# A two-stage token tower on one core: Q and K weights stored head-innermost, stacks filled by three transfers, units, maxima and routing spread anew over sixteen slots

## The chip, the cores and the metric

One core of one Trainium2 chip runs the whole program in one launch. The metric is device time in microseconds (us), lower is better; the time shown for a kernel is the median of its runs. A profile is of one further execution. The engines are PE (matrix multiply), DVE (VectorE), ACT (ScalarE), POOL (GpSimd) and SP (the queue that issues most DMAs). Each works through its own list of instructions in order, and waits on semaphores where it needs another's result.

## The reference, cut to what matters

Sixteen batches of 512 tokens, a hidden width of 512, 16 heads of 32.

```python
x = emb_table[sequences] * sqrt(128) + posenc          # 128 channels, transposed to [channel, token]
xc = conv1d(x, conv_w, causal, 3 taps) + conv_b
h  = concat([x, ext(x, spos0), xc, ext(xc, spos1)])     # ext: softmax over channels, then a 128x128 product
z  = layernorm(h)
q, k, v = z @ Wq.T + bq, z @ Wk.T + bk, z @ Wv.T + bv   # 16 heads of 32
attn = softmax(q k^T / sqrt(32)) v
h  = h + attn @ Wout.T + bout
xf = layernorm(layernorm(h)) * gamma + beta
cluster = argmax(sign(xf) @ cluster_sigs.T)             # 8 clusters of 8 tiles
tile    = argmax of sign(xf) @ tile_sigs.T in cluster   # 64 tiles of 8 channels
x_slice = xf[the tile's 8 channels]                     # min and max per tile over all tokens
out = h + layernorm(h) + spline(x_slice, tile's min and max, tables) put at the 8 channels
```

The per-tile minima and maxima run over all batches, so the spline part comes after the last batch, as a final stage.

## The kernel before, in words

**Batches and slots.** A batch of attention is 4 groups (g) of 4 heads, and a group has 4 key tiles (kt) of 128 keys. The program is a loop over batches, each of 16 slots: slot t works on group t // 4 and key tile t % 4. In every slot PE does four score products `S0` to `S3` (L668, one for each head, keys by queries), ACT their exponentials (L893), and PE the product with V of the slot before (`PV`, L691). POOL adds probability tiles in pairs (`presum`, L1317, at kt = 0 and kt = 2), PE sums these over keys with a matrix of ones (`SUM`, L701, in slots of kt = 1 and 3).

**Maxima.** The exponential needs the row maximum of a query's scores. So for the next group PE also computes the scores with queries as rows (`M` steps, L659, 16 per group), DVE takes the maximum of each (L1112), and at the start of a slot of kt = 3 DVE turns the 16 columns of maxima into a negated high part and a rest (`shift`, L1097, L1099). PE transposes them (unit `MT`, L642), ACT copies the result (L832), and SP writes it as two extra rows into the stack of Q (`shift_rows`, L503). `S0` of the next group waits for these rows.

**Units.** Everything else that PE does is cut into units, and the table `UNITS` says in which slot each stands and for which batch (offset 0, or 1 or 2 ahead, or -1). `Q0..Q3`, `K0..K3`, `V0..V3` are projections, each of 4 parts of 3 matmuls; `OUT0..OUT3` the output product; `ZT0..ZT3` transpose the normalised input; `EX, CONV, SEL0T, XCT, EXT0, SEL1T, EXT1` make the input of a batch two ahead. All units write one of two PSUM banks in turn (`BANK`, by their place in `ORDER`); a unit waits until the one before it in its bank is read (`wait_bank`). `order_of_slots` writes out each slot's order of steps: S, M, PV, parts of units, and `E` steps, at which ACT, DVE and SP read a unit's result. All engines follow this one order, each doing its own part of it.

**Stacks.** Q and K are held as fp32r in a high and a low part. A group's stack has 32 rows of high part twice and 32 of low part, for each of 4 heads side by side (`q_stack`, `k_stack`, three groups in a ring). ACT writes the high part of a projection (L824), DVE the low one (L980), with the 4 heads of 32 channels below one another in 128 partitions. SP moves them (`to_stack`): four transfers of one head each for the high part, four for the low part, then it waits until the high ones have landed and copies the 32 rows once more.

```python
for i in range(HG):
    sp.dma_start(stack[0:DH, at, i, :], hi[DH * i:DH * (i + 1), :]).then_inc(stack_hi, 16)
...
sp.wait_ge(stack_hi, 64 * (k + 1))
apart(sp, sync_carrier)
sp.dma_start(stack[again:again + DH, at, :, :], stack[0:DH, at, :, :]).then_inc(stack_in, 16)
```

**Softmax sums.** The sums go by SP too: `norm_gather` (L508, a slot of kt = 2) brings them into 128 partitions, DVE inverts them (L1116, in the same slot), `norm_spill` and `norm_spread` (L512, L516, kt = 3) spread them again, and DVE multiplies (L1122, kt = 0).

**After attention.** The input of a batch was written to memory (`spill`), and is loaded again at slot 15 (L567). POOL adds the output bias (L1329, slot 1); DVE adds each `OUT` and takes its statistics; POOL makes LayerNorm's coefficients for two rows of 128 tokens at a time, a pair (`ln2`, slots 7 and 11); ACT normalises (L860, L864, slots 8 and 13), POOL applies gamma and beta (`affine`, L1300, L1302, slots 9 and 13), ACT takes signs (L870, slots 10 and 15), DVE routes (`route`, 10 steps, slots 11 and 0), POOL masks (L1308, slots 11 and 1), DVE picks slices and updates the tiles' extremes (`pick`, 12 steps, slots 12 and 2). DVE puts one routing step between any two S, M or U steps of its slot. LayerNorm 1 of the next batch: DVE's statistics in slots 15 and 1, POOL in slot 3 (`ln1`), ACT's normalising in slots 5 and 6 (`z_tiles`, L779).

## Time and profile before

| | |
|---|---|
| median of 3 runs | 2673.17 us (2666.32 to 2679.2) |
| profiled execution | 2669.6 us, span 2667.8 us, mean granted clock 0.884 |
| PE busy | 2129.6 us, 80% |
| DVE, POOL, ACT busy | 1461.0, 1304.2 and 1106.0 us (55%, 49%, 41%) |
| first score product of a batch, first and last batch | 100.8 us and 2306.1 us after the start |
| end of the routing, start of the final stage | 2502.3 us |

PE's busy time counts matmuls that overlap, so 80% is not a measure of how near PE is to its best. The granted clock is the share of the full 2.4 GHz that PE was given; it has two levels here, 1.0 and 0.5. The times in the rows below are us from the start of the span, and a slot is taken from one `S0` to the next.

### The profile page before, as it was taken

To read this page: it belongs to the slowest core of one execution; us is meant where nothing else is said; L and a number is where in the kernel's file an instruction comes from. 1 tells how busy PE (TensorE), PEld (TensorE's weight loads), DVE (VectorE), ACT (ScalarE), POOL (GpSimd) and SP (SyncE) were. 2 spreads that over 40 slices of the span, in tenths; PEclk is the share of its full clock that TensorE was granted. 3 is DMA by queue.
4 is the path that set the end of the run, shared out by engine and by line. 5 is a ranking of instruction groups with operands and counts; after the bars stand their busy time and mean duration, and the time that the engine had idled before them with its cause. 6 is when DMAs were issued, how large, how long until landed. Compare 5 with 4: busy or idle time off the path is not lost.

```text
span 2667.8 us, 35844 instructions
## 1 busy us (share of the span) xinstructions
PE 2129.6 (80%) x9004; PEld 1177.4 (44%) x9004; DVE 1461.0 (55%) x2825; ACT 1106.0 (41%) x2100; POOL 1304.2 (49%) x1604
## 2 busy tenths in 40 slices
PE   4889888888988888888888888888888888895490
PEld 2545444444444444444444454444444444441370
DVE  4445564655655564555555555655565555654580
ACT  3344444544444444444443444444453444342200
POOL 1234454454445454464446454454455454455377
PEclk7989998998988999898989999888999899897555
DMA  3323232323223231323223232323323232221022
GB/s 115 88 65 85 65 86 51 96 61 80 73 65 86 69 85 50 95 69 75 75 69 83 66 87 56 86 68 77 77 68 85 61 89 60 69 57 32 16 2 2
DMA packets 132082, 182.82 MB, mean 69 GB/s; under 512 B 55696, under 2 KB 58640, under 8 KB 127760
## 3 DMA queue, kind: packets, MB, share of 16 engines
q1 hardware_dynamic: 120592, 175.83, 25.5%
q0 software_dynamic: 11264, 4.46, 1.6%
q8 instruction: 83, 1.36, 0.2%
q14 instruction: 143, 1.17, 0.1%
HBM read 43.60 MB, written 34.34 MB: 29 GB/s over the span
## 4 chain that ended last, share of the span: by engine, by line
PE 56%; SPq 12%; issue 9%; DVE 7%; ACT 7%; POOL 5%; DMA 4%; ACTq 0%; DVEq 0%; POOLq 0%
PE ps_u L587 16%; PE ps_u L638 9%; PE ps_m L659 8%; PE ps_t L668 7%; PE ps_v L691 6%; SPq L494 4%; PE ps_s L701 4%; SPq L491 4%; POOL out_h L1359 3%; DMA q_stack<-shift_t 2%; DMA rc<-recip 2%; ACT xf L860 2%; ACT emb L787 1%; PE ps_u L623 1%; PE ps_u L581 1%
## 5 line engine op out<-in xcount | busy, mean ns | idle before, releaser
L893 ACT ACTIVATE prob<-ps_t 128x512 f32<-128x512 f32 x1024 | 587.0, 598 | 976.5 <-PE ps_t L668 942.8
L1112 DVE TENSOR_REDUCE row_max<-ps_m 128x1 f32<-128x512 f32 x1024 | 697.3, 687 | 531.4 <-PE ps_m L659 527.6
L1317 POOL TENSOR_TENSOR prob<-prob 128x512 f32<-128x512 f32 x512 | 640.2, 1277 | 504.9 <-ACT prob L893 250.8
L668 PE MATMUL ps_t<-q_stack,k_stack 98*128 98x512 f32 x1024 | 486.1, 486 | 120.3 <-DMA q_stack<-shift_t 101.3
L659 PE MATMUL ps_m<-k_stack,q_stack 96*128 96x512 f32 x1024 | 499.4, 488 | 46.2 <-DVE row_max L1112 38.1
L638 PE MATMUL ps_u<-wo,attn_t 128*128 128x512 f32 x512 | 290.3, 671 | 89.1 <-DVE z_t_lo L976 67.5
L659 PEld LDWEIGHTS ps_m<-k_stack,q_stack 96*128 96x128 f32 x1024 | 203.2, 198 | 298.6 <-issue 145.5
L668 PEld LDWEIGHTS ps_t<-q_stack,k_stack 98*128 98x128 f32 x1024 | 204.6, 200 | 226.6 <-DMA q_stack<-shift_t 114.3
L691 PE MATMUL ps_v<-prob,v 128*32 128x512 f32 x2048 | 296.0, 651 | 0.0
L638 PEld LDWEIGHTS ps_u<-wo,attn_t 128*128 128x128 f32 x512 | 105.4, 214 | 179.9 <-issue 89.8
L1300 POOL TENSOR_TENSOR xf<-xf,gamma 128x512 f32<-128x512 f32 x64 | 81.5, 1273 | 203.2 <-ACT xf L860 203.2
L701 PE MATMUL ps_s<-prob,ones 128*32 128x512 f32 x1024 | 159.0, 675 | 0.8 <-POOL prob L1317 0.8
L980 DVE SCALAR_TENSOR_TENSOR qk_lo<-ps_u,bqk,qk_hi 128x512 fp32r<-128x512 f32 x128 | 95.5, 746 | 108.4 <-ACT qk_hi L824 108.1
L1359 POOL DMA_INDIRECT out_h<-sel_t,beta x64 | 100.7, 1573 | 68.2 <-DVE sel_t L1223 36.1
L1329 POOL TENSOR_TENSOR back_h<-back_h,bout 128x512 f32<-128x512 f32 x64 | 80.1, 1282 | 108.6 <-DMA back_h<-out_h 100.7
L1308 POOL TENSOR_TENSOR xf<-xf,onehot 128x1024 f32<-128x1024 f32 x32 | 64.5, 2016 | 132.0 <-DVE onehot L1040 131.9
L824 ACT ACTIVATE qk_hi<-ps_u,bqk 128x512 fp32r<-128x512 f32 x128 | 87.6, 685 | 92.8 <-PE ps_u L587 92.8
L587 PE MATMUL ps_u<-wv_hi,z_t_hi 128*128 128x512 f32 x256 | 116.4, 455 | 0.2 <-DVE qk_lo L980 0.2
L587 PE MATMUL ps_u<-z_t_hi,wq_hi 128*128 128x512 f32 x256 | 111.9, 437 | 1.5 <-DVE z_t_lo L976 1.5
L642 PE MATMUL ps_u<-ident,shift 128*32 128x128 f32 x64 | 19.5, 304 | 114.0 <-DVE shift L1099 114.0
L587 PE MATMUL ps_u<-z_t_hi,wk_hi 128*128 128x512 f32 x256 | 107.7, 421 | 1.4 <-DVE qk_lo L980 1.4
L1281 POOL TENSOR_SCALAR scr<-mv 128x2 f32<-128x2 f32 x32 | 7.3, 228 | 205.7 <-DVE mv L991 204.4
(192 smaller groups left out, 3231.1 us busy)
## 6 DMA issues: line engine op xcount, KB each, us to landing
q_stack<-qk_hi SPq DMA_DIRECT2D x256, 64.0 KB, 2.0
q_stack<-qk_lo SPq DMA_DIRECT2D x256, 64.0 KB
q_stack<-q_stack SPq DMA_DIRECT2D x64, 256.0 KB
k_stack<-qk_hi SPq DMA_DIRECT2D x256, 64.0 KB, 2.0
k_stack<-qk_lo SPq DMA_DIRECT2D x256, 64.0 KB, 2.0
k_stack<-k_stack SPq DMA_DIRECT2D x64, 256.0 KB, 3.0
recip<-norm_rows SPq DMA_DIRECT2D x64, 256.0 KB
back_h<-out_h SPq DMA_DIRECT2D x64, 256.0 KB, 3.5
```

The costliest lines, as they stand in the source:

```text
L491: sp.dma_start(stack[0:DH, at, i, :], hi[DH * i:DH * (i + 1), :]).then_inc(stack_hi, 16)
L494: sp.dma_start(stack[low:low + DH, at, i, :], lo[DH * i:DH * (i + 1), :]).then_inc(stack_in, 16)
L587: last = mm(out, lhs(a), rhs(w), start=(c == 0 and a == w), stop=(c == KT - 1 and w == 1))
L638: last = mm(bank, attn_t[:, attn_ring(phase, offset, part), j * P:(j + 1) * P], wo[:, part, :], start=(part == 0), stop=(part == KT - 1))
L659: mm(ps_m[:, s % 2, :], q_stack[0:SCORE_ROWS, at, i, qt * P:(qt + 1) * P], k_stack[0:SCORE_ROWS, at, i, :], start=True, stop=True).then_in ...
L668: mm(ps_t[:, i % 2, :], k_stack[0:SHIFT_ROWS, at, i, kt * P:(kt + 1) * P], q_stack[0:SHIFT_ROWS, at, i, :], start=True, stop=True).then_in ...
L691: last = mm(ps_v[DH * i:DH * (i + 1), :], v[:, kt, DH * hh:DH * (hh + 1)], prob[:, PROB_OF[kt], i, :], start=(kt == 0), stop=(kt == KT - 1))
L701: last = mm(ps_s[DH * i:DH * (i + 1), :], ones[:, 0:DH], prob[:, 2 * pair, i, :], start=(pair == 0), stop=(pair == 1))
L893: a(prob[:, PROB_OF[t % KT], i, :], ps_t[:, i % 2, :], ACT.Exp, scale=float(DH) ** -0.5).then_inc(prob_ready, 1)
L1112: vec.reduce_max(row_max[:, mg % 2, k:k + 1], ps_m[:, k % 2, :], X_AXIS).then_inc(max_ready, 1)
L1317: gp.tensor_tensor(total, total, prob[:, 1, i, :], ALU.add).then_inc(pre_add, 1)
L1359: gp.indirect_dma_start(out=rows8, out_offset=bass.IndirectOffsetOnAxis(ap=place[:, n, r:r + 1], axis=0), in_=delta[:, n, r, :], in_offset ...
```

## The change

Four things change together.

The columns of the Q and K weights are stored with the head as the innermost index of a group's 128 columns (`heads_outer`, `heads_inner`), so that a projection comes out with partition = channel * 4 + head; the biases are loaded in that order. ACT and DVE split the weights in four pieces each, instead of one.

`to_stack` then needs three transfers, each of all 128 partitions: high, high again, low. The wait for the landing of the high part goes.

The units, the maxima (5, 4, 4 and 3 in the four slots of a group, the last three being the first of the group after next), and the stages after attention stand in other slots. In a slot of kt = 3 `MT` follows the first part of another unit, and its `E` step comes one step later. DVE's `pick` is split in two stages, `pick_slices` and `extremes`.

The second pair's stages run one batch later, so the loop over batches has one more pass, and the explicit end of the routing goes.

```diff
 UNITS = [
+    [("V1", 0)],
+    [("K2", 0)],
     [("V2", 0)],
-    [("Q2", 0)],
-    [("K2", 0)],
-    [("MT1", 0), ("V3", 0)],
-    [("Q3", 0)],
+    [("V3", 0), ("MT1", 0), ("Q3", 0)],
+    [("K3", 0)],
     [("OUT0", -1)],
-    [("K3", 0), ("OUT1", -1)],
-    [("MT2", 0), ("OUT2", -1)],
-    [("ZT0", 1), ("ZT1", 1), ("ZT2", 1), ("ZT3", 1), ("OUT3", -1)],
-    [("Q0", 1), ("EX", 2)],
-    [("K0", 1), ("CONV", 2)],
-    [("MT3", 0), ("SEL0T", 2), ("XCT", 2)],
+    [("ZT0", 1), ("OUT1", -1), ("ZT1", 1)],
+    [("ZT2", 1), ("MT2", 0), ("OUT2", -1), ("ZT3", 1)],
+    [("Q0", 1)],
+    [("EX", 2), ("K0", 1)],
+    [("CONV", 2)],
+    [("OUT3", -1), ("MT3", 0), ("SEL0T", 2), ("XCT", 2)],
     [("Q1", 1), ("EXT0", 2)],
     [("K1", 1)],
     [("SEL1T", 2), ("V0", 1)],
-    [("MT0", 1), ("V1", 1), ("EXT1", 2)],
+    [("Q2", 1), ("MT0", 1), ("EXT1", 2)],
 ]
-MAX_STEPS = [[(1, s) for s in range(0, 5)], [(1, s) for s in range(5, 11)], [(1, s) for s in range(11, 16)], []]
+MAX_STEPS = [[(1, s) for s in range(3, 8)], [(1, s) for s in range(8, 12)], [(1, s) for s in range(12, 16)],
+             [(2, s) for s in range(0, 3)]]
-LN2_SLOT = [7, 11]
-NORM_SLOT = [8, 8, 13, 13]
-BASE_SLOT = [9, 9, 14, 14]
-AFFINE_SLOT = [9, 9, 13, 13]
-SIGN_SLOT = [10, 10, 15, 15]
-ROUTE_SLOT = [(11, -1), (0, -2)]
-MASK_SLOT = [(11, -1), (1, -2)]
-PICK_SLOT = [(12, -1), (2, -2)]
-RELOAD_SLOT = 15
-BOUT_SLOT = 1
+LN2_SLOT = [(7, -1), (15, -1)]
+NORM_SLOT = [(8, -1), (0, -2)]
+BASE_SLOT = [(9, -1), (1, -2)]
+AFFINE_SLOT = [(9, -1), (1, -2)]
+SIGN_SLOT = [(10, -1), (2, -2)]
+ROUTE_SLOT = [(11, -1), (3, -2)]
+MASK_SLOT = [(13, -1), (4, -2)]
+SLICE_SLOT = [(14, -1), (5, -2)]
+EXTREME_SLOT = [(1, -2), (9, -2)]
+RELOAD_SLOT = 2
+BOUT_SLOT = 3
-GATHER_SLOT = 3
-EMBED_SLOT = 5
+GATHER_SLOT = 5
+EMBED_SLOT = 8
-STATS_SLOT = [15, 1]
-LN1_SLOT = 3
-Z_SLOT = [5, 6]
+STATS_SLOT = [15, 0]
+LN1_SLOT = 1
+Z_SLOT = [3, 4]
...
+        shifts = [("U", name, off, 0) for name, off in UNITS[t] if name[:2] == "MT"]
+        rest = rest[:1] + shifts + rest[1:]
...
-                at = min(k + 2, len(steps))
+                at = min(k + (1 if unit[0][:2] == "MT" else 2), len(steps))
...
-    for b in range(B - 2, B + 1):
+    for b in range(B - 2, B + 2):
...
+        def heads_outer(row):
+            return row.rearrange("p (j i d) -> p j d i", j=G, i=HG)
+
+        def heads_inner(row):
+            return row.rearrange("p (j d i) -> p j d i", j=G, i=HG)
...
                 sp.wait_ge(qk_hi_ready, k + 1)
-                for i in range(HG):
-                    sp.dma_start(stack[0:DH, at, i, :], hi[DH * i:DH * (i + 1), :]).then_inc(stack_hi, 16)
+                sp.dma_start(stack[0:DH, at, :, :], hi).then_inc(stack_in, 16)
+                sp.dma_start(stack[again:again + DH, at, :, :], hi).then_inc(stack_in, 16)
                 sp.wait_ge(qk_lo_ready, k + 1)
-                for i in range(HG):
-                    sp.dma_start(stack[low:low + DH, at, i, :], lo[DH * i:DH * (i + 1), :]).then_inc(stack_in, 16)
-                sp.wait_ge(stack_hi, 64 * (k + 1))
-                apart(sp, sync_carrier)
-                sp.dma_start(stack[again:again + DH, at, :, :], stack[0:DH, at, :, :]).then_inc(stack_in, 16)
+                sp.dma_start(stack[low:low + DH, at, :, :], lo).then_inc(stack_in, 16)
...
                 for src, dst in ((prob[:, 0], wq), (v[:, :, :], wk), (attn_t[:, 0:KT], wv)):
-                    a(dst[0][:, :, :], src, ACT.Copy).then_inc(weight_hi, 1)
+                    for c in range(KT):
+                        last = a(heads_inner(dst[0][:, c, :]) if dst is not wv else dst[0][:, c, :],
+                                 heads_outer(src[:, c, :]) if dst is not wv else src[:, c, :], ACT.Copy)
+                    last.then_inc(weight_hi, 1)
...
-                        if kt == 2 and step[0] == "M" and maxima == 5 and present(an):
+                        if kt == 2 and step[0] == "M" and maxima == 4 and present(an):
...
-            for stage in (route, pick):
-                for count in stage(B - 1, 1):
-                    dve.wait_ge(route_vec, count)
```

## Rows read from the trace of the kernel before

**Rows 1.** Longest waits: who waited <- for whom, total us, times, longest us.

```profile
PE ps_u L642 <- DVE shift L1099: 114.0, 63, 4.7
...
PE ps_t L668 <- DMA q_stack<-shift_t: 101.3, 30, 4.7
...
PE ps_u L638 <- DVE z_t_lo L976: 67.5, 14, 4.9
```

**Rows 2.** Stretches, one per batch: length, engines' busy us, PE's clock, DMA, GB/s.

```profile
972.60:1122.50 149.90, 126.33 (x543) 68.81 (x542) 84.42 (x165) 67.73 (x132) 75.06 (x97) 0.92 0.29 74
...
sum 2205.30, PE 1859.96 PEld 1016.75 DVE 1235.30 ACT 1002.48 POOL 1091.59; mean PE 124.00 PEld 67.78 DVE 82.35 ACT 66.83 POOL 72.77
```

**Rows 3.** Stretches, slots 0, 2, 4, 5, 8, 11, 12, 13, 15 of that batch.

```profile
972.60:979.10 6.50, 6.50 (x32) 4.18 (x30) 6.16 (x13) 3.78 (x8) 0.35 (x1) 1.00 0.60 188
...
986.90:995.70 8.80, 6.53 (x30) 3.88 (x29) 8.06 (x20) 2.86 (x5) 8.01 (x8) 1.00 0.43 100
...
1006.30:1014.20 7.90, 7.87 (x30) 4.96 (x31) 3.77 (x6) 2.80 (x5) 0.00 (x0) 0.78 0.09 34
1014.20:1022.30 8.10, 8.10 (x35) 3.55 (x34) 4.28 (x7) 4.35 (x8) 5.01 (x4) 1.00 0.42 96
...
1039.30:1056.40 17.10, 11.59 (x44) 5.98 (x42) 8.58 (x13) 7.75 (x13) 11.05 (x14) 0.80 0.12 46
...
1073.00:1083.20 10.20, 5.00 (x32) 1.99 (x30) 7.65 (x20) 4.00 (x8) 2.69 (x2) 0.98 0.53 132
1083.20:1093.70 10.50, 9.79 (x30) 5.73 (x31) 7.60 (x17) 4.85 (x14) 4.31 (x4) 0.69 0.07 25
1093.70:1101.70 8.00, 8.00 (x41) 4.52 (x40) 5.04 (x10) 4.45 (x9) 0.00 (x0) 1.00 0.47 100
...
1109.30:1122.50 13.20, 9.04 (x35) 4.45 (x34) 2.52 (x7) 3.97 (x9) 7.16 (x7) 0.74 0.34 93
```

**Rows 4.** Timeline of SP: start, us, instruction; K1's transfers, then the gather.

```profile
1104.63 2.44 SPq L491 DMA_DIRECT2D k_stack<-qk_hi  x4
...
1109.80 0.51 SPq L497 DMA_DIRECT2D k_stack<-k_stack  x1
...
1111.63 0.81 SPq L508 DMA_DIRECT2D rc<-recip  x1
```

**Rows 5.** Timeline of DVE behind that gather, slot 15.

```profile
1114.46 0.25 DVE L1116 RECIPROCAL rc<-rc 128x16 f32<-128x16 f32 x1 [4.97 <-DMA rc<-recip]
```

**Rows 6.** Timeline of ACT in slot 8: first of four normalising steps, then ZT2, ZT3.

```profile
1045.63 0.81 ACT L860 ACTIVATE xf<-back_h,coef 128x512 f32<-128x512 f32 x1
...
1048.74 1.06 ACT L819 ACTIVATE z_t_hi<-ps_u 128x512 fp32r<-128x512 f32 x2
```

**Rows 7.** Timeline of PE in slot 1: two projections' matmuls, one behind the other.

```profile
985.25 0.40 PE L587 MATMUL ps_u<-z_t_hi,wq_lo 128*128 128x512 f32 x1
985.49 0.39 PE L587 MATMUL ps_u<-z_t_lo,wq_hi 128*128 128x512 f32 x1
```

**Rows 8.** The page's groups by line: busy us, mean ns of one, idle before, releaser.

```profile
L893 ACT ACTIVATE prob<-ps_t 128x512 f32<-128x512 f32 x1024 | 587.0, 598 | 976.5 <-PE ps_t L668 942.8
...
L980 DVE SCALAR_TENSOR_TENSOR qk_lo<-ps_u,bqk,qk_hi 128x512 fp32r<-128x512 f32 x128 | 95.5, 746 | 108.4 <-ACT qk_hi L824 108.1
...
L824 ACT ACTIVATE qk_hi<-ps_u,bqk 128x512 fp32r<-128x512 f32 x128 | 87.6, 685 | 92.8 <-PE ps_u L587 92.8
```

**Rows 9.** Source view of L567, a batch's four reloads of 256 KB.

```profile
DMA to landing us min/median/max: 2.8/3.2/4.1
```

**Rows 10.** Source view of L1122: duration min/median/max in ns, first and last start.

```profile
L1122 DVE TENSOR_TENSOR attn_t<-attn_t,recip x64: 678/681/1743, 165.8 to 2446.2; 128x512 f32<-128x512 f32 x64
```

**Rows 11.** Timeline of PE in the setup.

```profile
50.99 0.45 PE L581 MATMUL ps_u<-ident,h_emb 128*128 128x128 f32 x1 [7.43 <-DVE wv_lo L940]
```

**Rows 12.** Timeline of POOL after the last batch: second pair's ln2 begins; first pair's mask.

```profile
2472.62 0.22 POOL L1281 TENSOR_SCALAR scr<-mv 128x2 f32<-128x2 f32 x1
...
2479.77 1.96 POOL L1308 TENSOR_TENSOR xf<-xf,onehot 128x1024 f32<-128x1024 f32 x1
```

More of the change, by code:

```diff
@@ L522, in batch @@
                         prepare()
-                    for r in range(R):
-                        if BASE_SLOT[r] == t and present(b - 1):
-                            n = b - 1
-                            sp.wait_ge(base_ready, n * R + r + 1)
-                            apart(sp, sync_carrier)
-                            sp.dma_start(out_rows[n, r], back_h[:, r, :]).then_inc(base_out, 16)
+                    for pair, (slot, off) in enumerate(BASE_SLOT):
+                        if t == slot and present(b + off):
+                            for r in (2 * pair, 2 * pair + 1):
+                                sp.wait_ge(base_ready, (b + off) * R + r + 1)
+                                apart(sp, sync_carrier)
+                                sp.dma_start(out_rows[b + off, r], back_h[:, r, :]).then_inc(base_out, 16)
                     an, ag = group_before(b, t // KT)
@@ L822, in unit @@
                     act.wait_ge((q_mm, k_mm)[which], G * n + j + 1)
[L823 removed]
+                    wait(act, (q_stack_in, k_stack_in)[which], 48 * (G * n + j))
                     a(qk_part[0][:, which, :], bank, ACT.Identity, bias=bqk[:, which, j:j + 1]).then_inc(qk_hi_ready, 1)
@@ L854, in stages @@
                     sel_exps(b + 2, 1, unit_bank("XCT").rearrange("p (t c) -> p t c", t=KT))
-                n = b - 1
-                for r in range(R):
-                    if present(n) and NORM_SLOT[r] == t:
-                        act.wait_ge(ln2_pool, LN2_STEPS * (2 * n + r // 2 + 1))
-                        wait(act, route_vec, ROUTE_STEPS * (2 * n + r // 2 - 1) + CHOOSE_STEPS + 1)
-                        a(xf[:, r % 2, :], back_h[:, r, :], ACT.Identity, bias=coef[:, r, 3:4],
-                          scale=coef[:, r, 2:3]).then_inc(xn_ready, 1)
-                        act.wait_ge(xn_ready, R * n + r + 1)
-                        a(back_h[:, r, :], back_h[:, r, :], ACT.Identity, bias=coef[:, r, 1:2],
-                          scale=coef[:, r, 0:1]).then_inc(base_ready, 1)
@@ L866, in stages @@
-                for r in range(R):
-                    if present(n) and SIGN_SLOT[r] == t:
-                        act.wait_ge(xf_ready, R * n + r + 1)
-                        wait(act, route_vec, ROUTE_STEPS * (2 * n + r // 2 - 1) + 2)
-                        a(sign[:, r % 2, :], xf[:, r % 2, :], ACT.Sign).then_inc(sign_ready, 1)
+                for pair, (slot, off) in enumerate(NORM_SLOT):
+                    if t == slot and present(b + off):
+                        n = b + off
+                        act.wait_ge(ln2_pool, LN2_STEPS * (2 * n + pair + 1))
+                        wait(act, route_vec, ROUTE_STEPS * (2 * n + pair - 1) + CHOOSE_STEPS + 1)
+                        for r in (2 * pair, 2 * pair + 1):
+                            a(xf[:, r % 2, :], back_h[:, r, :], ACT.Identity, bias=coef[:, r, 3:4],
+                              scale=coef[:, r, 2:3]).then_inc(xn_ready, 1)
+                            act.wait_ge(xn_ready, R * n + r + 1)
+                            a(back_h[:, r, :], back_h[:, r, :], ACT.Identity, bias=coef[:, r, 1:2],
+                              scale=coef[:, r, 0:1]).then_inc(base_ready, 1)
@@ L872, in free_prob @@
+                for pair, (slot, off) in enumerate(SIGN_SLOT):
+                    if t == slot and present(b + off):
+                        n = b + off
+                        wait(act, route_vec, ROUTE_STEPS * (2 * n + pair - 1) + 2)
+                        for r in (2 * pair, 2 * pair + 1):
+                            act.wait_ge(xf_ready, R * n + r + 1)
+                            a(sign[:, r % 2, :], xf[:, r % 2, :], ACT.Sign).then_inc(sign_ready, 1)
             def free_prob(b, t, i):
@@ L1065, in pick, with extremes, step @@
                 yield step(vec.tensor_scalar(off_mask[:, :, :], onehot[:, :, :], 1.0, BIG, ALU.subtract, ALU.mult))
+                assert done[0] + CHOOSE_STEPS == SLICE_STEPS
+            def extremes(n, pair):
+                first = ROUTE_STEPS * (2 * n + pair) + SLICE_STEPS
+                done = [0]
+                def step(ins):
+                    done[0] += 1
+                    ins.then_inc(route_vec, 1)
+                    return first + done[0]
                 for r in range(2):
@@ L1071, in pick @@
                     yield step(vec.tensor_tensor(tile_min[:, :], tile_min[:, :], cand, ALU.min))
-                assert done[0] + CHOOSE_STEPS == ROUTE_STEPS
+                assert done[0] + SLICE_STEPS == ROUTE_STEPS
             def routing(b, t):
-                for slots, stage in ((PICK_SLOT, pick), (ROUTE_SLOT, route)):
+                for slots, stage in ((SLICE_SLOT, pick_slices), (EXTREME_SLOT, extremes), (ROUTE_SLOT, route)):
                     for pair, (slot, off) in enumerate(slots):
@@ L1321, in batch @@
                     g, kt = divmod(t, KT)
+                    for pair, (slot, off) in enumerate(MASK_SLOT):
+                        if t == slot and present(b + off):
+                            mask_xf(b + off, pair)
                     if kt == 2 and present(b):
```

46 lines of the change are left out of this document (25 added, 21 removed).

## The prediction

> **What bounds the kernel now.** I read the stretches by batch first. Fifteen batches take 2205.3 us from one first score product to the next; the one at 972.6 takes 149.9, of which PE is busy 126.3 at a granted clock of 0.92, while DVE, POOL and ACT are busy 84, 75 and 68 [rows 2]. So the batches set the time, and in them PE's in-order list: its work, its pauses, and its clock. The missing 0.08 of the clock is 12.0 us of full-clock time per batch; PE's busy time at 2.4 GHz alone would lie between 114 (all of that fell on work) and 126.
>
> The slots of that batch show where the pauses are [rows 3]. Slots 0, 5 and 13 (6.5, 8.1 and 8.0 us) have PE busy throughout at clock 1.00. Slot 8 has 5.5 us idle, slot 11 has 5.2, slot 15 has 4.2. The half clock (1.2 GHz) comes behind the long pauses: slots 4, 8, 12 and 15 stand at 0.78, 0.80, 0.69 and 0.74. Slot 2, with a single pause of 2.3 us, stands at 1.00.
>
> The waits name what ends the pauses [rows 1]: `MT` on the shift (114.0 us), `S0` on the shift rows' DMA (101.3), `OUT3` on the low part of ZT (67.5). Two of these go back to one cause, SP's list. For K1 SP issues its four high transfers in 2.44 us, four low ones, and the copy at 1109.80; only at 1111.63 does it issue the gather of the softmax sums [rows 4], behind which DVE stands idle 4.97 us before the reciprocal [rows 5], and the shift stands behind that. In slots 3 and 11 the shift rows stand behind K2's and K0's transfers in the same way. The third is ACT's: in slot 8 it makes four normalising steps of 0.81 before the last two copies of ZT, from 1045.63 to 1048.74 [rows 6].
>
> **The floor that stays.** All of PE's work stays, in other slots. An fp32r matmul costs 0.235 from start to start [rows 7], so an M step costs that, and a projection's 12 cost 2.82. From slot 0 (5 M, V) a slot's base (four S, PV) is 6.5 - 1.18 - 2.82 = 2.5; from slot 13 (6 M, K, SUM) a SUM is 8.0 - 2.5 - 1.41 - 2.82 = 1.27; from slot 5 (6 M, OUT, SUM) an OUT is 2.92 [rows 3]. A batch: 16 bases 40.0, 64 M 15.0, 12 projections 33.8, 8 SUM 10.2, 4 OUT 11.7, five fp32 matmuls of CONV and EXT at a quarter of an OUT 3.6, and 36 transposes of 128 columns at half a matmul 4.2 (an estimate): 118.5 us, inside 114 to 126. Today's pauses and half clock are 148.9 (the mean of the 13 full batches: 2205.3 less the first's 128.1 and the last's 142.1) - 118.5 = 30.4 us per batch.
>
> **Stack in three transfers.** Per projection SP issues 3 for 9. One for 32 rows costs 0.61 (2.44 / 4) and the copy 0.51; I take 0.6 for one of 128 rows, bounds 0.33 (the four reloads lie between) and 2.4 (if it cost four of the old). That is 1.8 for 5.7, and the wait for a landing is gone. The last third is issued when the low part is there: matmul's end 0.4, ACT 0.69, DVE 0.75 [rows 8] and gaps, about 2.5 us after K's last matmul; landing like a reload, 3.2 median, 2.8 to 4.1 [rows 9], so 5.3 to 6.6 after K. The gather goes out at about 3.1 and DVE has it near 6, when the last maximum of that slot (6.0 to 6.5 us) is due: wait gone. K stands in slots 1, 4, 9 and 13, never next to a slot of kt = 3, so shift rows find SP free; behind `MT` each of these slots now has 5 us or more of PE work, against 3.3 for copy, issue and landing (0.7 + 0.6 + 2.0). The 101.3 us go.
>
> **MT and M at kt = 3.** `MT` now comes after one M and a part of another unit, about 2.6 us into the slot; the shift is due 1 to 2 us into it (last maximum, reciprocal, two small steps). The 114.0 go. What could be late next is the first `M` there, which needs a stack that was projected two slots earlier: 5.3 to 6.6 against a slot of 6.2 to 6.7 plus 0.3. I take 0.
>
> **ZT over slots 6 and 7.** No normalising step stands between their copies: the 5.5 us of slot 8 go. The last ZT's low part comes behind OUT2's two DVE steps, about 2.8 us into slot 8, where Q0 wants it at 2.0: 0.8.
>
> **New waits, per batch.** I walked each slot's list with the durations above. Slot 3: Q3 has V3's bank and comes directly behind it; ACT does an exponential (0.6) and two normalising copies (0.8 each) before V3's copy: 1.6. Slot 11: its second `S2` waits for ACT, which still has slot 10's exponentials, signs and CONV: 1.2; SEL0T has OUT3's bank, and OUT3's add stands behind route on DVE: 2.2. Slot 12: EXT0 waits as today until ACT has read XCT's bank: 1.5. Slot 15: EXT1 has Q2's bank, directly behind it (0.4 + 0.69 + 0.75): 1.8. Slots 1 and 9: four normalising steps (3.2) before the next exponential: 0.4 and 1.25. Slots 7 and 8: 0.5 and 0.8. DVE's route in slot 3 beside POOL's bias: 1.0. Small ones: 0.7. Sum 13.0, none of them as long as a pause behind which the clock fell, but slot 11 has two; I add 1 us for half clock. A batch: 118.5 + 13.0 + 1 = 132.5, bounds 118.5 (none) and 141 (twice the waits with some of the half clock back).
>
> **Stages moved, at nothing.** POOL's 75 us lie evenly: ln2 (7.2, [rows 12]) in slots 7 and 15 ends before its normalising step, bias in slot 3 ends before slot 5's OUT0; mask, presum and gather have a slot each. The reload moves from slot 15 to 2, behind the gather in SP's list; its 1 MB lands by slot 3 and delays only the sums' way back, due in slot 4. If POOL were late, presum would hold the exponentials of kt = 3; 2 to 3 us of cover there.
>
> One row speaks against this spreading. The multiplication L1122, two inputs in SBUF, takes 681 ns at the median and 1743 at most [rows 10], and the long ones run beside POOL's additions. The change puts route (six steps with two such inputs) beside the bias, and the second pair's extremes (eight) beside gamma and beta. I took 1.0 for it; the other end is 14 steps by 1.06, 14.8 us of DVE. The Trainium skill (SBUF — State Buffer, section "SBUF: two separate sides") states that VectorE, with two SBUF inputs, and GpSimd share a port pair that one instruction holds to its end while the other blocks; the trace agrees with 1743 beside 681. By that rule alone the second rival below would be the forecast.
>
> **Setup and end.** The first ZT waited 7.43 us for DVE's split of the weights [rows 11]; twelve pieces instead of three cost some starts, and Q's and K's rows are read with a stride: +2, bounds 0 and +7. At the end the second pair's ln2 runs from 2472.62 to 2479.77, and the first pair's mask waits for it [rows 12]; now it is the other way round: +3 at most, as the mask's 1.96 and the slices come first. One more pass of the loop has nothing to compute.
>
> **Sum.** Thirteen full batches save 148.9 - 132.5 = 16.4 each, 213; the first (128.1) and the fifteenth (142.1), with fewer stages, some 11 and 15; the last one's early slots 12: 251. Less 5: 246. The profiled execution took 2669.6 (span 2667.8 and 1.8 around it); 2669.6 - 246 = 2424. It lies 3.6 under the median 2673.17, 0.13%, which I leave.
>
> **The rivals.**
> *PE nearly free.* The bank and ACT waits overlap each other, and the clock stays at 2.4 GHz. For it: slots 0, 5, 9, 10 and 13 run so today. Against: the new same-bank neighbours are in the table. At 122 per batch: 13 x 26.9 + 17 + 21 + 16 - 5 = 399, 2271.
> *VectorE behind GpSimd.* Most of the 14.8 us come onto the path: DVE has some 7.3 + 6 us of work in slot 3 against PE's 12, and 6.4 + 4 in slot 9 against 8.6; maxima come late and the half clock returns. At 141: 13 x 7.9 + 6 + 7 + 6 - 5 = 117, 2553. Against it: extremes run between maxima, one per step, and most steps end before POOL starts.
> *Stack too late (slower).* Place: the first `M` of slots 3, 11 and 15, directly behind `S0`; PE's list stands, `S1`, `PV` and `MT` behind it, ACT and SP for those. If transfers of 128 rows, four to a partition, land one after the other at over 4 us each, the last comes 14 us after K, 7 late: 3 x 7 = 21 per batch, 16 times 336: 2669.6 - 246 + 336 = 2760. It decides from 246 / 48 = 5.1 us late. Against it: four reloads of the same size land in 2.8 to 4.1.
> *The change doesn't do what it says.* Issuing 128 rows costs 2.4: SP is busy 7.2 per projection instead of 5.7, gather and shift rows are late as today, only ZT's and some of `MT`'s pauses go, 8 per batch: about 2550. It shares the second rival's price.
>
> **How the numbers follow.** Forecast 0.58 (132.5 per batch, own range 2350 to 2490), PE nearly free 0.15 (2271), VectorE or SP late 0.20 (2553, up to 2650), stack too late 0.07. The range 2290 to 2580 takes all of the forecast, about a third of the first rival and two thirds of the second. Within 0.5% of 2669.6, which is about what a measurement of this kernel can tell from no change, lie 0.03, from the upper end of the second rival; slower 0.07; faster 0.90.
>
> **What would show it.** A batch of 130 to 135 in the stretches; a granted clock over 0.95 there; `MT`'s wait under 30 us and `S0`'s under 15 in all; the gather issued within 4 us of K. New lines should be Q3 on V3's copy, SEL0T on OUT3's add, EXT1 on Q2's low part. It is wrong if a stack's landing leads the waits of L659, if the clock stays at 0.92, or if DVE's route grows past 8 us.

## The result, and the profile after

The changed kernel takes 2558.64 us (median of 4 runs, 2556.02 to 2563.67), the kernel before 2676.18 in the same session: a ratio of 0.957, interval 0.953 to 0.960. Faster, as forecast, but the forecast was 2424: of 246 us, 106 came in the profiled executions (2669.6 to 2563.7). The time lies inside the stated range, near its upper end.

| Part of the execution | Forecast, us | Measured, us |
|---|---|---|
| start to first `S0` | +2 | +15.6 (100.8 to 116.4) |
| first batch | -11 | -7.5 |
| 13 full batches | -213 | -94.8 (148.85 to 141.56 each) |
| fifteenth batch | -15 | -11.7 |
| the rest | -9 | -7.5 |
| sum | -246 | -105.9 |

So the miss lies in the full batch: 141.6 where 132.5 was forecast. The stretches by batch of the changed kernel, one of fifteen and the sum of all (columns as in [rows 2]):

```profile
945.00:1083.71 138.71, 121.71 (x544) 65.40 (x543) 91.38 (x166) 67.87 (x130) 75.91 (x96) 0.96 0.45 79
...
sum 2091.28, PE 1816.97 PEld 982.52 DVE 1335.09 ACT 999.01 POOL 1099.53; mean PE 121.13 PEld 65.50 DVE 89.01 ACT 66.60 POOL 73.30
```

TensorE (PE) is busy 121.1 of them instead of 124.0, at a clock of 0.93 to 0.97. The DMA share went from 0.29 [rows 2] to 0.45, though the page counts the same bytes. Slots 2, 3, 5, 8, 9, 11 and 15 of the batch at 945.00, answering [rows 3]:

```profile
959.34:965.20 5.86, 5.86 (x30) 3.87 (x28) 3.43 (x6) 3.90 (x7) 5.78 (x5) 1.00 0.71 107
965.20:981.29 16.09, 11.76 (x50) 6.39 (x48) 9.11 (x17) 5.00 (x9) 11.54 (x10) 0.89 0.39 96
...
987.39:994.76 7.37, 7.37 (x33) 2.96 (x32) 5.95 (x10) 4.06 (x8) 5.60 (x5) 1.00 1.07 145
...
1011.83:1018.28 6.45, 6.45 (x33) 4.14 (x31) 5.84 (x10) 3.85 (x7) 5.07 (x5) 1.00 0.01 4
1018.28:1030.10 11.82, 9.04 (x41) 4.71 (x40) 9.21 (x14) 6.61 (x11) 10.37 (x8) 0.86 0.67 122
...
1036.29:1050.73 14.44, 10.80 (x43) 4.28 (x41) 9.23 (x22) 5.09 (x14) 6.94 (x5) 0.88 0.21 50
...
1073.10:1083.71 10.61, 7.87 (x39) 3.89 (x38) 4.05 (x10) 3.83 (x7) 5.08 (x5) 1.00 0.11 31
```

Slot 8 is down from 17.1 us to 6.45; part of that is work that went to other slots, but TensorE was idle for 5.5 of the 17.1 and is now busy throughout: ZT's split worked. Slots 3 and 11, two of the three slots of kt = 3 in which `M` now reads a new stack behind `S0`, take 16.09 and 14.44. Slot 11 took 10.20 before, and its growth is work that moved in (TensorE is busy 10.80 of it instead of 5.00), but both slots have some 4 us of idle time (4.3 and 3.6). In them and in slot 9 the clock falls to 0.89, 0.88 and 0.86, behind a pause in each. TensorE's waits in the changed kernel, answering [rows 1] (total us, times, longest):

```profile
PE ps_m L666 <- DMA k_stack<-qk_lo: 82.8, 36, 6.1
PE ps_u L588 <- DVE emb L966: 48.6, 16, 10.9
...
PE ps_u L588 <- DVE back_h L1005: 29.5, 13, 2.9
...
PE ps_u L630 <- DVE qk_lo L1000: 21.9, 15, 1.5
PE ps_u L594 <- ACT v L838: 20.9, 16, 1.4
...
PE ps_u L649 <- DVE shift L1131: 12.7, 15, 1.2
```

`MT`'s wait on the shift went from 114.0 to 12.7, `OUT3`'s on ZT is gone, and `S0`'s on the shift rows is down from 101.3 to 0.6. The lines forecast as new are there: SEL0T behind OUT3's addition (L1005), EXT1 behind Q2's low part (L1000), Q3 behind V3's copy (L838). At the head are two that were taken as nothing: the stack's landing, and EX waiting for the addition of the position encoding (L966). And VectorE's wait for the gather [rows 5], which was to go, has grown (before, then after):

```profile
DVE rc L1116 <- DMA rc<-recip: 83.0, 22, 5.7
```

```profile
DVE rc L1148 <- DMA rc<-recip: 105.7, 45, 3.5
```

Both DMA waits show in SP's timeline of slots 2 and 3 (start, us, instruction), against [rows 4]:

```profile
960.26 0.57 SPq L501 DMA_DIRECT2D k_stack<-qk_hi  x1
960.88 0.61 SPq L502 DMA_DIRECT2D k_stack<-qk_hi  x1
961.54 0.62 SPq L504 DMA_DIRECT2D k_stack<-qk_lo  x1
962.20 0.62 SPq L515 DMA_DIRECT2D rc<-recip  x1
```

SP issues 0.6 us apart and has the gather out 2 us after the first transfer, as forecast. But the low part's landing is not a reload's 3.2 [rows 9]. The source view of L504, all 128 of them:

```profile
DMA to landing us min/median/max: 5.5/6.8/7.9
```

And so TensorE stands before `M`, and VectorE before the reciprocal (one row of each timeline):

```profile
968.58 0.49 PE L666 MATMUL ps_m<-k_stack,q_stack 96*128 96x512 f32 x1 [2.98 <-DMA k_stack<-qk_lo]
```

```profile
968.61 0.25 DVE L1148 RECIPROCAL rc<-rc 128x16 f32<-128x16 f32 x1 [3.21 <-DMA rc<-recip]
```

961.54 + 6.8 is 968.3, 8.1 us after the first transfer's issue, and some 9 us after K's last matmul (8.9 to 9.1 for K0, K1 and K2, as means). The nine transfers of before took as long: from the first issue at 1104.63 to the copy's at 1109.80 [rows 4], and a median of 3.0 for the copy's own landing, are 8.2. Only nothing read a stack so soon: before, a slot of kt = 3 had no `M`.

### The profile page after: what moved, and what is told of

It reads as the page before. It is cut to its first block, busy times and chain, and to the rows that moved or that the text cites. A ratio compares the mean times of both kernels' runs of the same rounds, so it can differ in the third digit from the quotient of the medians.

```text
span 2561.9 us, 34889 instructions
## 1 busy us (share of the span) xinstructions
PE 2091.7 (82%) x9004; PEld 1147.0 (45%) x9004; DVE 1580.7 (62%) x2834; ACT 1110.1 (43%) x2109; POOL 1316.3 (51%) x1604
## 3 DMA queue, kind: packets, MB, share of 16 engines
q8 instruction: 83, 1.36, 0.3%
## 4 chain that ended last, share of the span: by engine, by line
PE 58%; DVE 11%; DMA 10%; issue 9%; ACT 6%; POOL 4%; SPq 1%; DVEq 0%; ACTq 0%; POOLq 0%
PE ps_u L594 16%; PE ps_m L666 8%; PE ps_u L645 8%; DMA k_stack<-qk_lo 8%; PE ps_v L698 8%; PE ps_t L675 7%; PE ps_s L708 4%; POOL out_h L1387 2%; PE ps_u L588 2%; DMA rc<-recip 2%; PE ps_u L630 1%; ACT qk_hi L834 1%; DVE row_max L1144 1%; DVE qk_lo L1000 1%; DVE key L1100 1%
## 5 line engine op out<-in xcount | busy, mean ns | idle before, releaser
L666 PE MATMUL ps_m<-k_stack,q_stack 96*128 96x512 f32 x1024 | 474.8, 464 | 142.7 <-DMA k_stack<-qk_lo 82.8
L666 PEld LDWEIGHTS ps_m<-k_stack,q_stack 96*128 96x128 f32 x1024 | 199.1, 195 | 364.5 <-issue 233.2
L645 PE MATMUL ps_u<-wo,attn_t 128*128 128x512 f32 x512 | 264.9, 623 | 16.9 <-DVE attn_t L1154 14.2
L1000 DVE SCALAR_TENSOR_TENSOR qk_lo<-ps_u,bqk,qk_hi 128x512 fp32r<-128x512 f32 x128 | 95.8, 748 | 119.6 <-ACT qk_hi L834 119.6
L708 PE MATMUL ps_s<-prob,ones 128*32 128x512 f32 x1024 | 152.9, 657 | 3.1 <-POOL prob L1345 3.1
L645 PEld LDWEIGHTS ps_u<-wo,attn_t 128*128 128x128 f32 x512 | 95.9, 196 | 117.3 <-issue 94.1
L594 PE MATMUL ps_u<-z_t_hi,wk_hi 128*128 128x512 f32 x256 | 113.0, 441 | 0.4 <-DVE qk_lo L1000 0.4
L594 PE MATMUL ps_u<-wv_hi,z_t_lo 128*128 128x512 f32 x256 | 105.1, 411 | 0.0
L594 PE MATMUL ps_u<-z_t_hi,wq_lo 128*128 128x512 f32 x256 | 104.2, 407 | 0.0
L594 PE MATMUL ps_u<-wv_lo,z_t_hi 128*128 128x512 f32 x256 | 103.9, 406 | 0.0
```

The costliest lines, as they stand in the source:

```text
L594: last = mm(out, lhs(a), rhs(w), start=(c == 0 and a == w), stop=(c == KT - 1 and w == 1))
L645: last = mm(bank, attn_t[:, attn_ring(phase, offset, part), j * P:(j + 1) * P], wo[:, part, :], start=(part == 0), stop=(part == KT - 1))
L666: mm(ps_m[:, s % 2, :], q_stack[0:SCORE_ROWS, at, i, qt * P:(qt + 1) * P], k_stack[0:SCORE_ROWS, at, i, :], start=True, stop=True).then_in ...
L708: last = mm(ps_s[DH * i:DH * (i + 1), :], ones[:, 0:DH], prob[:, 2 * pair, i, :], start=(pair == 0), stop=(pair == 1))
L1000: vec.scalar_tensor_tensor(qk_part[1][:, which, :], bank, bqk[:, which, j:j + 1], qk_part[0][:, which, :].bitcast(F32), ALU.add, ALU.subtr ...
```

## The experiments

All times below are medians with the ratio to the kernel before, run beside it. "A batch" means an average over batches 2 to 13, summed from the trace.

**1. The transfers by themselves.** At SP's end of the changed kernel, with little else in the rings, the same 256 KB go into 32 rows of a stack, then into all 128 rows of another tile, alone and three together; everything before is untouched. One line of each kind, without its semaphore:

```
sp.dma_start(st[0:DH, 0, :, :], hi)        # alone, then three (rows 0, 32 and 64 on): 32 rows of 8 KB each
sp.dma_start(wide[:, 0, :], hi)            # alone, then three: 128 rows of 2 KB
sp.dma_start(st[0:DH, 1, :, :], st[0:DH, 0, :, :])   # three, 32 rows to 32 rows
for i in range(HG): sp.dma_start(st[0:DH, 2, i, :], hi[DH*i:DH*(i+1), :])   # four of 64 KB
```

> The changed kernel, with test transfers of 256 KB (and four of 64 KB) added on the SP queue in the final stage, where it has nothing else to do; output unchanged. Theory A (the target limits: 128 rows of 2 KB that go into 32 partitions move at about 1.35 us per 256 KB): alone such a transfer lands after 3.0 to 3.5 us, of three in a row the last lands 5.5 to 6.8 us after its own issue, while three of the same size into 128 partitions land within 3.5 us of their issue. Theory B (the source or the number of rows limits): 128 rows into 128 partitions are as slow as into 32, 5.5 us or more for the third, and 32 rows of 8 KB land faster. Theory C (only the load of the other transfers in a batch makes it slow): all three forms land within 3.5 us here.

2561.39 us for the whole. SP's timeline of the first round; each group is issued when the one before has landed:

```profile
2382.14 0.65 SPq L590 DMA_DIRECT2D k_stack<-qk_hi  x1
2386.34 0.62 SPq L593 DMA_DIRECT2D k_stack<-qk_hi  x1
2387.01 0.59 SPq L594 DMA_DIRECT2D k_stack<-qk_hi  x1
2387.65 0.61 SPq L595 DMA_DIRECT2D k_stack<-qk_lo  x1
2394.46 0.51 SPq L598 DMA_DIRECT2D z_t_hi<-qk_hi  x1
2396.83 0.50 SPq L601 DMA_DIRECT2D z_t_hi<-qk_hi  x1
2397.38 0.59 SPq L602 DMA_DIRECT2D z_t_hi<-qk_hi  x1
2398.03 0.60 SPq L603 DMA_DIRECT2D z_t_hi<-qk_lo  x1
2400.61 0.60 SPq L606 DMA_DIRECT2D k_stack<-k_stack  x1
...
2406.94 2.41 SPq L612 DMA_DIRECT2D k_stack<-qk_hi  x4
```

Three into 32 rows each take 2394.46 - 2386.34 = 8.1 us, as in the batches; three into 128 rows 2400.61 - 2396.83 = 3.8; alone 4.2 against 2.4. The 4.2 is above the 3.0 to 3.5 that theory A gave; its 6.8 for the third is met. Same source, same bytes, little else in the rings: the slow side is the target of 32 rows. Copies from 32 rows to 32 take 6.3 for three. The landings in the trace are 1.76 to 2.05 us apart for 32 rows (mean 1.90) and 0.67 to 0.77 (mean 0.72), nearly the pace of issue, for 128. The Trainium skill (SBUF — State Buffer, section "Door 1: The DMA port swizzle") states that partitions 0 to 63 reach only 8 of 16 ports, and gives about half the rate for a target of 32 rows; the trace agrees on the direction, with a factor of some 2.6 (1.90 by 0.72 us, the means above). The third transfer goes to rows 64 to 95, which are not among those partitions, and still lands 1.76 us behind the second; why is open.

**2. The two halves of the change.** The old slots with the new layout and three transfers, and the new slots with the old layout and nine.

> The kernel before, with the head-innermost weights and the three transfers alone; units, maxima and routing in the old slots. Theory A: with a slot of kt = 3 between K and the first maximum the slow landing is covered, SP is free some 4 us earlier, S0's wait on the shift rows (101 us) falls under 30, MT's (114) to about 80, ZT's pause in slot 8 stays; a batch of 142 to 145, about 2600. Rival (the transfers only move the wait from SP's list into the DMA rings): 2650 to 2680, the same as before.

2646.31, ratio 0.992 (0.989 to 0.995): about 1% from the transfers, far from theory A's 2600 and just under the rival's 2650. `S0`'s wait on the shift rows, expected under 30, is 93.7, and `MT`'s, expected near 80, is 101.1.

> The changed kernel, with the old weights and the nine transfers, so the new slots alone. Theory A: a stack is ready about 10 us after K, 1 to 2 later than with three, and the gather of the sums stands behind it again, so the first maximum and MT wait longer in slots 3, 11 and 15: 2600 to 2680, slower than the change. Rival (three transfers are no better than nine, as they land no sooner): within 1% of 2559.

2578.86, ratio 0.969 (0.964 to 0.973): some 3% from the slots, as the rival had it (within 1% of 2559). There `M` waits 87.9 us for the copy (82.8 for the low part in the changed kernel): as the landings said, three transfers fill a stack hardly sooner than nine.

**3. The stack read later.** The first `M` in slots of kt = 3 goes behind the sums:

```diff
-        rest = interleave([("M", *m) for m in MAX_STEPS[t % KT][1:]], parts)
-        first = [("M", *m) for m in MAX_STEPS[t % KT][:1]]
+        ahead = 0 if t % KT == KT - 1 else 1
+        rest = interleave([("M", *m) for m in MAX_STEPS[t % KT][ahead:]], parts)
+        first = [("M", *m) for m in MAX_STEPS[t % KT][:ahead]]
```

> The changed kernel, with the first maximum step of a slot of kt = 3 put behind SUM instead of directly behind S0. Theory A (the stack's landing, some 9 us after K's last matmul, holds PE in slots 3, 11 and 15): the wait of the maximum's matmul on the last transfer, 82.8 us, falls under 15, the half clock behind it mostly goes, a batch falls from 142 to 134 to 137 and the time from 2559 to about 2460. Rival D (VectorE behind GpSimd is what makes the batch long): within 1% of 2559, as DVE's work and POOL's are the same.

2559.51, ratio 0.960 (0.957 to 0.963): not a microsecond gained, where theory A had about 2460. Rival D's number came, but experiments 4 and 7 bring the time down with the same work on VectorE and GpSimd, so its mechanism alone does not hold it. The stack's wait is gone from the batches, and in its place stand (TensorE's waits):

```profile
PE ps_u L650 <- DVE shift L1132: 94.6, 56, 3.5
PE ps_m L667 <- DVE row_max L1145: 66.3, 46, 4.1
```

VectorE stands 113.0 us at the gather, and `MT`, which had been covered by the stack's wait, now waits for the shift behind it. The maxima are late in slot 5. VectorE's timeline there, and GpSimd's:

```profile
976.77 4.85 DVE L1086 TENSOR_SCALAR tile_score<-onehot 128x128 f32<-128x128 f32 x1
981.55 1.96 DVE L1145 TENSOR_REDUCE row_max<-ps_m 128x1 f32<-128x512 f32 x3
```

```profile
976.60 4.93 POOL L1346 TENSOR_TENSOR prob<-prob 128x512 f32<-128x512 f32 x4
```

An operation that takes 0.23 us at its shortest (of 32) begins just after GpSimd's first addition has begun and ends just behind its fourth, 0.1 us later; TensorE stood 3.93 us for the maxima behind it. The Trainium skill (SBUF — State Buffer, section "SBUF: two separate sides") states that the port pair which VectorE and GpSimd share is held for a whole instruction while the other engine blocks; the row agrees in that VectorE is held up, 4.85 for 0.23, but over four instructions in a row, which that sentence does not cover.

**4. The gather sent ahead, alone and with the later read.**

```diff
-                        if t % KT == 2 and step == ("S", 0) and present(an):
+                        if t % KT == 1 and step == ("S", 3) and present(an):
                             norm_gather(an, ag)
```

> The changed kernel with one SP step moved: the gather of the sums' reciprocals goes out in the slot before (at the step ahead of K's stack transfers, as soon as ScalarE has copied the sums) and not behind K's three transfers. Theory G (the gather's lateness is a second cost of the slow stack: it waits behind the three transfers on SP and lands beside them 6.4 us after its issue): VectorE's wait on the gather falls from 105.7 us (45 waits) to under 30, and the row maxima and the shift behind it come sooner; but TensorE's waits on the stack (6.1 us a batch) stay, since the stack lands no sooner, so the time falls little, 2520 to 2560. Rival S (the stack alone): VectorE's wait goes, the time stays within 0.5% of 2559. Rival L (load): the gather's 2048 small packets in front of the stack's make the stack land later, and the time rises by 0.5 to 1%.

2558.59, ratio 0.957 (0.955 to 0.959). VectorE's wait for the gather is gone from its list, but TensorE stands at the stack as before, which fits rival S and the upper end of theory G. (The gather that the expectation gives 2048 small packets has 128, of 64 bytes, in the trace.)

```profile
PE ps_m L666 <- DMA k_stack<-qk_lo: 87.7, 37, 6.3
```

> The changed kernel with both edits: the stack's first read behind the sums in the last slot of each group (as in the run with the late first maximum) and the gather ahead of K's transfers. In the run with the late read alone TensorE lost no more to the stack (0 of 6.1 us a batch) but 6.2 us more to VectorE's shift (slots 3, 5, 7, 11, 15) and 3 us more to the row maxima in slot 5, where one VectorE operation on 128 columns that took 0.66 us in the changed kernel took 4.8 us beside GpSimd's additions. Theory G (the shift is late because VectorE stands at the gather): the shift's waits fall by 3 to 5 us a batch, the time is 2470 to 2520. Rival P (VectorE and GpSimd in each other's way set the end of these slots): the gather's wait goes, the shift and the maxima are as late as before, 2540 to 2570.

2436.46, ratio 0.911 (0.908 to 0.913): 122 us, where each edit alone gave none. It is more than either theory expected.

| | gather behind the transfers | gather ahead |
|---|---|---|
| `M` first | 2558.6 | 2558.6 |
| `M` behind the sums | 2559.5 | 2436.5 |

TensorE's waits with both edits, then slots 3, 5 and 11 of the batch at 889.61:

```profile
PE ps_m L667 <- DVE row_max L1145: 39.1, 42, 3.1
...
PE ps_u L650 <- DVE shift L1132: 16.2, 15, 1.4
```

```profile
909.84:921.27 11.43, 9.99 (x49) 6.01 (x48) 8.62 (x17) 4.89 (x9) 7.38 (x7) 1.00 0.54 135
...
927.37:935.05 7.68, 7.57 (x33) 2.94 (x32) 6.39 (x11) 4.05 (x8) 6.58 (x7) 1.00 0.92 132
...
977.51:989.40 11.89, 9.00 (x43) 3.93 (x41) 10.86 (x22) 5.17 (x14) 7.08 (x5) 1.00 0.25 59
```

Slots 3 and 11 are 4.7 and 2.6 us shorter than in the changed kernel and stand at clock 1.00. Stack and gather were two waits side by side behind one cause, on two engines, and both led to `MT`.

**5. The same with nine transfers.** The kernel of experiment 4 with the old layout.

> The fastest kernel so far (late read of the stack, gather ahead of K's transfers, 2436 us) with the weights' old layout and nine transfers per stack again. In the changed kernel the nine cost 20 us (2579 against 2559). Theory N (with the read late, the landing no longer counts; what the nine cost is SP's issues and the rings' load on other transfers): 2436 to 2450. Rival M (the nine land so much later, and the shift rows, the gather and the spread stand behind them on SP, that the waits come back): 2470 to 2520.

2436.89, ratio 0.911 (0.908 to 0.915), the same. With the read late and the gather ahead, the three transfers are worth nothing.

**6. The landing as forecast.** The order is that of the changed kernel; the two high transfers bring 16 of the 512 columns, so most of the high part is left out and only the time means anything. The short ones stand in 12 of the 16 batches; the last two and the first two have whole ones:

```diff
+                cols = T if isinstance(n, int) else 16
-                sp.dma_start(stack[0:DH, at, :, :], hi).then_inc(stack_in, 16)
-                sp.dma_start(stack[again:again + DH, at, :, :], hi).then_inc(stack_in, 16)
+                sp.dma_start(stack[0:DH, at, :, 0:cols], hi[:, 0:cols]).then_inc(stack_in, 16)
+                sp.dma_start(stack[again:again + DH, at, :, 0:cols], hi[:, 0:cols]).then_inc(stack_in, 16)
```

> The changed kernel with its order untouched, but from the third batch on the two transfers of a high part into a stack carry 16 of the 512 columns (64 bytes a packet and not 2 KB); the third, of the low part, is whole. It leaves out most of the high parts, so its scores are not the reference's; only its time is read. It makes the stack land about when the prediction had it. Theory T (the mis-sized term is the landing: 8.1 us from the first transfer's issue where 5.3 to 6.6 were taken, and the gather behind it): the low part lands 4.2 to 5 us after its own issue and not 6.8, the gather about 2 to 3 us sooner, TensorE's waits on the stack fall from 6.1 us a batch to under 2.5, and the time falls to 2430 to 2490. Rival U (the two orders, the late read and the gather ahead, gained for another reason than the landing, as more room on VectorE): the waits on the stack go and the time stays above 2530.

2502.98, ratio 0.936 (0.934 to 0.939): half way, above the one theory's interval and under the other's. The low part now lands 4.0 us after its issue, at the upper end of the 2.8 to 4.1 that was forecast (the trace tells this for Q's transfers), and slot 5 (of 7.37 us above) takes back a part (the landing by L505, the batch's slot 5, and the operation of experiment 3 in ns):

```profile
DMA to landing us min/median/max: 3.9/4.0/8.0
```

```profile
964.28:975.02 10.74, 7.96 (x34) 3.07 (x32) 9.44 (x10) 4.05 (x8) 7.86 (x8) 0.96 0.26 51
```

```profile
L1086 DVE TENSOR_SCALAR tile_score<-onehot x32: 226/230/5633, 359.3 to 2340.0; 128x128 f32<-128x128 f32 x32
```

Slot 3 is 11.9 us a batch, 4.4 less; slot 5 is 10.9, 3.2 more, by TensorE's 3.0 for the maxima. The edit also takes load off what is queued beside the stacks, the gather and the reloads, so it is not the landing of the stack alone.

**7. That operation out of slot 5,** for experiments 6 and 3:

```diff
-SLICE_SLOT = [(14, -1), (5, -2)]
+SLICE_SLOT = [(14, -1), (6, -2)]
```

> The run with the short transfers of the high parts (2503 us; it leaves out most of the high parts, so only its time is read), and VectorE's picking of the slices for the second pair of rows in slot 6 and no longer in slot 5. In that run the waits on the stack were gone (0.3 us a batch), but slot 5 had grown from 7.6 to 10.9 us: one VectorE operation on 128 columns took 3.3 to 5.6 us beside GpSimd's additions, and TensorE waited 3.0 us for the row maxima behind it. Theory W (the landing and the wait that took its place are the whole difference between 2559 and the 2436 of the two orders): slot 5 is back at 7.6, and the time is 2435 to 2465. Rival X (VectorE is as late elsewhere): the wait shows up in slot 6 or 8, and the time stays within 0.7% of 2503.

2462.09, ratio 0.922 (0.921 to 0.924). Slot 5 is 7.3 us again, and a batch takes 133.5. (Moving the operation in the changed kernel by itself was not run; there it takes 0.79 us in slot 5, as a mean.)

> The late read of the stack without the gather ahead (2559.5 us, no gain), and the picking of the slices in slot 6 as in the run before. There TensorE waited 3.0 us a batch in slot 5 for maxima behind the slowed operation, and 5.2 us in slots 3, 11 and 15 for the shift behind the gather. Theory W: only the first goes, with 1 to 3 us of half clock behind it, 2500 to 2530. Rival Y (the gather's lateness makes both, by pushing all of VectorE's work of slots 3 to 5 back): VectorE's work of slot 6 meets GpSimd as that of slot 5 did, and the time stays within 0.7% of 2559.

2523.14, ratio 0.946 (0.944 to 0.947): 36 us of what the late read had gained and lost came back. The waits on the shift behind the gather stayed, 1.1, 2.8 and 1.0 us a batch in slots 3, 11 and 15.

**8. EX's wait.** The position encoding one slot sooner (`EMBED_SLOT = 7` for 8).

> The changed kernel with one number changed: VectorE adds the position encoding to the gathered embeddings at the end of slot 7, no longer at the end of slot 8 behind Q0's low part. Theory E (slot 9's 2.69 us of idle TensorE per batch is the transposes EX waiting for that addition, and the 2.0 us of half clock in slots 9 and 10 lie behind it): the wait goes and the time falls by 14 batches x 2.7 to 4 us, to 2503 to 2521. Rival H (hidden by the next wait): EX goes sooner but what follows in slot 9 waits instead (the row maxima on VectorE, K0's bank), and the time stays within 0.5% of 2559.

2559.0, ratio 0.957 (0.954 to 0.960). EX's 2.69 us a batch went, but TensorE then waited 0.57, 1.73 and 1.43 us in slots 8 to 10, mostly for the row maxima: rival H. With both edits of experiment 4 and that of 7:

> The late read of the stack, the gather ahead of K's transfers, the position encoding in slot 7, and the picking of the slices for the second pair of rows in slot 6 and no longer in slot 5 (where the late read had put VectorE's one slow operation beside four additions of GpSimd). If the four costs are separate, they add up: 6 (stack) + 2.7 (embedding) and 2 to 4 of half clock a batch less the shift's remaining waits, 2420 to 2460. If each only uncovers the next wait on VectorE, 2500 to 2540.

2449.49, ratio 0.917 (0.915 to 0.919): inside the 2420 to 2460 that separate costs were to give, but 13 us slower than experiment 4, which has two of the four edits. So the costs did not add up.

**9. Two attempts at more.** On the kernel of experiment 4, OUT3 at the end of slot 10, so that SEL0T finds its bank free:

> The fastest kernel so far (2436 us) with OUT3 moved from the head of slot 11 to the end of slot 10, in the same place of the order of the units, so that VectorE adds its result before it starts on the routing of slot 11. There TensorE waits 2.98 us a batch with SEL0T's transposes for that addition in the same bank. Theory B (that wait is on the path): 14 batches x 2 to 3 us less, 2394 to 2408. Rival V (VectorE is full in slot 11, 11.6 of 12.2 us, and sets its length whatever TensorE waits for): the wait turns into one on the row maxima or the shift, and the time stays within 0.7% of 2436.

2453.12, ratio 0.919 (0.917 to 0.920). SEL0T's wait went, and `MT` waited 3.0 us a batch for the shift in the same slot: VectorE is nearly full there, busy 9.4 of 10.3 us. And EXT1 and Q2 changing places:

```diff
-    [("Q2", 1), ("MT0", 1), ("EXT1", 2)],
+    [("EXT1", 2), ("MT0", 1), ("Q2", 1)],
```

> The fastest kernel so far (2436 us) with EXT1 and Q2 changing places in slot 15. There EXT1 waits 1.44 us a batch for VectorE's low part of Q2 in the same bank. Theory B (that wait is on the path, and the unit that follows Q2 in its bank, V1 in the next slot, comes late enough): 1.2 to 2 us a batch less, 2408 to 2420. Rival V (the wait moves: EXT1 waits for ScalarE's copy behind SEL1T, or V1 for Q2's low part): within 0.5% of 2436.

2404.16, ratio 0.901 (0.900 to 0.903): the fastest kernel of the study, 6% under the changed one. Its batches, one of fifteen and the sum of all:

```profile
872.15:1004.22 132.07, 119.65 (x543) 65.43 (x542) 93.75 (x166) 67.39 (x130) 76.27 (x96) 0.97 0.46 83
...
sum 1935.39, PE 1758.92 PEld 970.67 DVE 1334.34 ACT 989.76 POOL 1102.80; mean PE 117.26 PEld 64.71 DVE 88.96 ACT 65.98 POOL 73.52
```

It gained more than EXT1's wait (1.44 us x 14 = 20): the slow operation of experiment 3, which still hit single batches of experiment 4 (longest 4.94 us), is 1.12 at most here. Why it meets GpSimd no more was not tried.

## Why the prediction was wrong

**The step that failed** is the stack's landing: "landing like a reload, 3.2 median, 2.8 to 4.1", from which "I take 0" followed for the first `M` at kt = 3. A reload fills 128 rows; a stack's transfer fills 32, and takes 4.2 alone and 6.8 as the third of three (experiment 1). That is 8.1 us from the first issue and 8.9 to 9.1 from K's last matmul, where 5.3 to 6.6 were taken; the first `M` is due 5.3, 6.1 and 6.7 us after the first issue in slots 3, 11 and 15, and TensorE waited 3.04, 1.61 and 1.45 there, 6.1 us a batch. The bounds were taken from transfers of the same size, not of the same target. The copy of the kernel before has such a target [rows 4], but it landed in 3.0 with only the last transfers of 64 KB beside it; no row of before has several of 256 KB on their way into 32 rows at once, so what the trace left open should have been bounded wide and not at 4.1. This is the mechanism of the rival *Stack too late*, at less than a third of its price of 21 us a batch; the sign that the prediction named for being wrong, the stack's landing at the head of L659's waits (now L666), is what the trace shows.

**Its second half** was the gather: "DVE has it near 6 ... wait gone". It was issued when forecast and VectorE had it 6.4 us later, behind the same transfers; before, that took 2.8. Experiments 3 and 4 show that taking away either wait alone left the time as it was; in experiment 3, 36 us of the lost gain were the operation in slot 5 (experiment 7). Experiments 6 and 7 show that a landing near the forecast one, with that operation moved away, gives 2462, and a batch of 133.5 where 132.5 was forecast. So nearly 100 of the 135 us that were missing are the landing with what came of it.

**The new waits,** 13.0 a batch forecast, 19.1 measured:

| Wait | Forecast | Measured |
|---|---|---|
| stack before `M` | 0 | 6.10 |
| EX on the position encoding | not seen | 2.69 |
| Q3 on V3's copy | 1.6 | 1.36 |
| SEL0T on OUT3 | 2.2 | 2.33 |
| second `S2` of slot 11 | 1.2 | 0 |
| EXT0 | 1.5 | 0.70 |
| EXT1 on Q2 | 1.8 | 1.44 |
| slots 1 and 9 | 1.65 | 0.54 |
| slots 7 and 8 | 1.3 | 0.84 |
| route and small ones | 1.7 | 3.13 |

Without the first two rows the walk through the slots' lists was a little too high: 13.0 for 10.3. EX was overlooked: its input is now added at the end of slot 8, behind Q0's low part on VectorE. In the changed kernel nothing of it could be got back (experiment 8); on the kernel of experiment 4 it was not tried alone.

**Half clock.** 1 us a batch was taken. The records show 13.1 us a batch at the lower of the two levels (24.2 before), most of it in slots 3, 9, 11 and 15, which lengthens them by at most half of that, 6.5. Of the 9.1 us missing per batch 6.1 are waits, and the other 3.0 are what is left; the clock can account for them, but no run takes it by itself. With both waits gone (experiment 4) 8.8 us a batch are at the lower level, and 6.3 in the fastest kernel.

**The floor** of 118.5 agrees with the traces: a batch of the changed kernel less its waits (19.1) is 122.8, and less half of its time at the lower clock, the most that this can cost, 116.3; the same for the fastest kernel gives 119.2 and 116.1.

**VectorE behind GpSimd,** the second rival, had 2553 as its price, and 2558.6 is near it, but by chance. Its steps did get longer: route and extremes take VectorE 20.0 us a batch instead of 12.3, about half of the rival's 14.8 more. But TensorE waits 2.1 us a batch for row maxima, and waited 2.3 before, and route stays under the sign's 8 us in either slot (6.8 and 5.6). Only when an edit moved VectorE's steps by some microseconds did it bind, and then by one operation of 0.23 us, at 3 us a batch.

**Setup** was +2 and is +15.6: the first ZT waits 10.72 us for the weights' split where it was 7.43 [rows 11], TensorE has 61.6 us of work instead of 55.5 ahead of the first `S0`, as Q2 and three maxima now stand there, and the first of these maxima waits 4.6 us for its stack. The first term was expected, the other two were not. They do not come back at the end, which is 7.5 shorter where 9 were forecast.

## What to carry to other kernels

Price a transfer by a row with the same target and the same company, not the same bytes: 32 rows took 4.2 us where 128 took 2.4, and three at once 8.1 against 3.8. When a late input blocks two engines, take both waits away in one experiment before calling either harmless: here each edit alone was worth 0 and both 122 us, though the later read was worth 36 once one slow operation was out of its way. And move the reader before speeding up the transfer; with the reader late and the gather ahead, nine transfers did as well as three.
